# A decoder block on one core: the MLP's first quads placed inside the end of cross attention, and the experts' first work inside the end of the MLP

## The chip, the core and the metric

The kernel runs on one core of a Trainium2 chip. The metric is the device time in microseconds (us) of one execution; the median of the runs is compared. A core has five engines that run side by side, each through its own list of instructions in order: PE (TensorE, matrix products), DVE (VectorE), ACT (ScalarE), POOL (GpSimd) and SP (SyncE, which here only starts transfers). They wait for each other on semaphores.

## What is computed

The input x has 64 batches of 128 rows of 128 numbers. The reference is three residual parts one after the other:

```
x = x + latent_attention(layernorm(x))
x = x + xattn(layernorm(x), ctx)       # inside: y = ln(y + self_attention(y)); y = ln(y + cross_attention(y, ctx))
                                       #         y = ln(y + gelu(y @ ffW1 + b1) @ ffW2 + b2)
x = x + experts(layernorm(x))          # 16 experts, the best 6 by a router, gates normalized
```

The expert part computes all 16 products of each batch, 128x128 by 128x2048, and sums them with gates that are zero for the ten experts not chosen.

## The kernel before

X (the residual), Y (the inner y of xattn) and T (the normalized rows of the expert part, transposed) stay on the chip for all 64 batches. The work runs in stages, each a software pipeline written out by hand for every engine: a step function is called with a step number, and works on different items at different offsets from it.

**Pairs.** The attention stages go by pairs of batches. The second attention stage has 64 pairs, 0 to 31 for self and 32 to 63 for cross attention (`NP` is 32). In step g the offsets of `AHEAD` mean: `norm` and `proj` of pairs g+3 and g+2, `score` of g+1 (row maxima, L730), `soft` of g (transposed scores and exp, L649), `vals` of g-1 (L538), `tran` of g-2 (transposes back, L556, L590; DVE divides, L741; ACT copies, L689), `outp` of g-3 (output product, L580; DVE adds, L762, and takes statistics; POOL normalizes, L860 to L872, the last of which writes Y and counts `done`). Past step 60 the front offsets have nothing left, and the steps become sparse: step 63 holds the last `soft`, step 64 the last `vals`, step 65 the last `tran`, step 66 the last `outp`.

**Quads.** The MLP goes by 16 quads of four batches (`NQ` is 16). `pipeline` calls steps -2 to 18, with steps 4 to 13 in a loop. In step s: POOL copies Y of quad s+2 into a buffer `yb` (L945); PE transposes quad s+1 (L954) and ACT copies that to `yT`; PE makes the first product of quad s in four chunks (L967), ACT applies Gelu to each (L1002), PE makes the second product (L989), ACT adds the bias (L1014); PE transposes quad s-1 back (L960); DVE adds, normalizes and updates X (L1020 to L1072), with the reciprocal roots on POOL (L932, L934); for quad s-2 DVE makes the normalized rows of the expert part (`t2`, L1057); for quad s-3 PE transposes them (L973), ACT copies them (L1008, L1009), PE makes the router's product (L982) and DVE writes the logits L (L1066).

**Experts.** For each batch n, PE makes four products of 512 columns (two groups of two, L1178 and L1184, each 512 columns taking two instructions), into four banks; two sets of banks alternate. ACT scales eight experts' results by their gates (L1206), POOL adds these up (L1223 to L1229), DVE multiplies and adds the other eight (L1256) and the sum of POOL, and SP stores the result. The gates of a quad are 14 small stages on DVE (`gate_stage`, L1112 to L1159) with an Exp on ACT (L1190) between. Quads 0 and 1 get theirs before the first batch, the others between the batches. POOL copies each quad's rows from T into `tb` (L1213) for PE.

**What orders the stages.** Every engine ends the pair steps before it begins the MLP, and waits for `done` of all 64 pairs. All four end the MLP and wait for the logits of all 16 quads before they begin the experts. The lines are L1326 to L1330 for DVE and the same for PE (L1349 to L1353), ACT (L1368 to L1372) and POOL (L1388 to L1392).

**Shared memory.** The MLP's `yb`, `yT` and `oT` lie in V, whose four slots belong to pairs s modulo 4; `hT` lies in P0, which holds the exps of even pairs; the experts' `tb`, `sc` and `padd` lie in P0 too. PE's outputs of the stages share the eight banks SS, PB (B0 and B1), B2 and B3.

## Time and profile before

| | us |
|---|---|
| median of 3 runs | 1405.65 (1401.29 to 1407.12) |
| profiled execution | 1408.78 |
| its span from first to last instruction | 1406.8 |
| PE busy | 1238.5 (88%) |
| DVE busy | 1183.8 (84%) |
| ACT busy | 986.8 (70%) |
| POOL busy | 794.4 (56%) |

The page of the profile gives each engine's busy time, a strip of 40 slices of the span with busy shares in tenths, the chain of work that ended last, and the costliest groups. The timeline gives single instructions in order of time. A row of it has start and duration in us, the engine, the line of the kernel, the operation with what it writes and reads, and in brackets how long the engine had been idle before it and who released it. Equal neighbours are merged, with their count and the time from the first start to the last end. "PEclk" is the clock that PE was granted, 1.00 being 2.4 GHz and 0.50 being 1.2 GHz.

### The profile page before, as it was taken

The numbers are of one execution on the slowest core, as the hardware profiler recorded it, in microseconds if no ns is written. First come the engines' busy times: TensorE is split into PE (matmuls) and PEld (weight loads), VectorE is DVE, ScalarE is ACT, GpSimd is POOL, SyncE is SP. The second block draws the span as 40 slices with busy tenths as digits, with TensorE's granted clock in tenths as the row PEclk, the third lists the DMA queues.
The fourth block names the chain that finished last, engine by engine and source line by source line (L and its number), as shares of the span: only waits on it lengthen the run. The fifth ranks groups of instructions, "written<-read, shape, count | busy, mean of one in ns | idle before, by whom it ended". The sixth has DMA issues, their size and how long they took to land.

```text
span 1406.8 us, 51112 instructions
## 1 busy us (share of the span) xinstructions
PE 1238.5 (88%) x19272; PEld 828.6 (59%) x19272; DVE 1183.8 (84%) x3002; ACT 986.8 (70%) x1912; POOL 794.4 (56%) x1252
## 2 busy tenths in 40 slices
PE   3888888985799999999999999997899969999998
PEld 2666666663577777777777777775455543333333
DVE  3899999984799999998888888883487769999998
ACT  1888888884588888888888888883445436565564
POOL 3888888861256666664444444445233326667666
PEclk9999999997699999999999999997899989999999
DMA  7200000000000000000000000000000000000000
GB/s 166 68 3 3 3 3 3 3 3 1 2 3 3 3 3 3 3 3 13 17 17 13 17 17 13 17 7 2 0 1 0 0 0 10 20 17 18 19 17 23
DMA packets 25707, 18.92 MB, mean 13 GB/s; under 512 B 3888, under 2 KB 22816, under 8 KB 25504
## 3 DMA queue, kind: packets, MB, share of 16 engines
q1 hardware_dynamic: 25504, 16.00, 4.3%
q8 instruction: 153, 2.51, 0.7%
q14 instruction: 50, 0.41, 0.1%
HBM read 11.80 MB, written 4.19 MB: 11 GB/s over the span
## 4 chain that ended last, share of the span: by engine, by line
PE 37%; issue 21%; DVE 21%; POOL 12%; ACT 7%; POOLq 1%; DVEq 1%; SPq 0%; ACTq 0%; DMA 0%
DVE V L1256 7%; PE B L226 5%; PE SS L967 4%; PE B L989 4%; DVE negm L730 3%; PE PB L568 3%; PE PB L255 2%; PE PB L287 2%; ACT QKT L718 2%; PE B L550 2%; POOL r L868 2%; POOL rstdc L825 2%; DVE O L1236 2%; PE PB L290 2%; PE B L279 2%
## 5 line engine op out<-in xcount | busy, mean ns | idle before, releaser
L730 DVE TENSOR_REDUCE negm<-SS 128x8 bf16<-128x1024 f32 (+1 forms) x256 | 302.4, 1181 | 39.2 <-PE SS L507 37.2
L860 POOL TENSOR_TENSOR r<-r,mvc 128x256 f32<-128x256 f32 x64 | 39.2, 612 | 214.6 <-DVE mvc L812 214.6
L515 PE MATMUL SS<-mT,sel 32*128 32x128 bf16 (+1 forms) x2048 | 153.4, 225 | 0.7 <-ACT T L649 0.6
L519 PE MATMUL SS<-QKT 32*128 32x128 f16 (+1 forms) x2048 | 146.1, 217 | 0.0
L1223 POOL TENSOR_TENSOR P<-P 128x512 f32<-128x512 f32 x64 | 81.0, 1266 | 67.6 <-ACT P L1206 67.6
L507 PE MATMUL SS<-QKT 32*128 32x128 f16 (+1 forms) x2048 | 102.1, 217 | 17.8 <-DVE negm L730 10.0
L519 PEld LDWEIGHTS SS<-QKT 32*128 32x128 f16 (+1 forms) x2048 | 111.9, 113 | 0.2
L515 PEld LDWEIGHTS SS<-mT,sel 32*128 32x128 bf16 (+1 forms) x2048 | 107.9, 112 | 2.1 <-issue 1.0
L507 PEld LDWEIGHTS SS<-QKT 32*128 32x128 f16 x2048 | 72.7, 93 | 46.4 <-DVE negm L730 30.4
L1206 ACT ACTIVATE P<-B,gate 128x128 f32<-128x128 f32 x256 | 70.2, 412 | 34.7 <-PE B L1178 34.7
L358 DVE SCALAR_TENSOR_TENSOR T<-T,causal 128x1024 f32<-128x1024 f32 x64 | 85.5, 1358 | 0.0
L358 DVE SCALAR_TENSOR_TENSOR P<-P,causal 128x1024 f32<-128x1024 f32 x64 | 84.7, 1345 | 0.0
L649 ACT ACTIVATE T<-SS,maskbias 120x1024 f32<-120x1024 f32 x64 | 71.5, 1117 | 17.9 <-PE SS L519 15.8
L649 ACT ACTIVATE P<-SS,maskbias 120x1024 f32<-120x1024 f32 x64 | 71.5, 1117 | 15.8 <-PE SS L519 13.7
L1206 ACT ACTIVATE P<-SS,gate 128x128 f32<-128x128 f32 x256 | 69.2, 381 | 14.4 <-PE SS L1178 14.4
L652 ACT ACTIVATE P<-SS 128x1024 f32<-128x1024 f32 x64 | 65.9, 1029 | 13.2 <-PE SS L519 13.2
L652 ACT ACTIVATE T<-SS 128x1024 f32<-128x1024 f32 x64 | 65.9, 1029 | 10.9 <-PE SS L519 10.9
L538 PE MATMUL B<-T,V 128*32 128x128 f32 (+1 forms) x2048 | 71.2, 280 | 0.5 <-ACT OT L658 0.5
L538 PE MATMUL B<-P,V 128*32 128x128 f32 (+1 forms) x2048 | 71.5, 281 | 0.0
L1184 PE MATMUL PB<-w_e,P 128*128 128x512 f32 x128 | 61.6, 604 | 9.8 <-DVE V L1256 9.8
L718 ACT ACTIVATE QKT<-PB 128x1024 f16<-128x1024 f16 x64 | 65.2, 1018 | 3.0 <-PE PB L623 3.0
L833 POOL TENSOR_TENSOR xn<-X,mv 128x256 f32<-128x256 f32 x32 | 19.6, 613 | 79.8 <-DVE mv L772 79.4
(218 smaller groups left out, 3894.5 us busy)
## 6 DMA issues: line engine op xcount, KB each, us to landing
out_dram<-O SPq DMA_DIRECT2D x64, 64.0 KB, 1.5
cx<-in_ctx SPq DMA_DIRECT2D x32, 120.0 KB, 2.1
mask_rows<-in_mask_Bx1xS2x_bk SPq DMA_DIRECT2D x1, 960.0 KB, 12.3
w_f<-in_L_xattn_ffW SPq DMA_DIRECT2D x2, 256.0 KB, 3.3
X<-in_x SPq DMA_DIRECT2D x1, 256.0 KB, 2.9
gb<-in_L_xattn_g SPq DMA_DIRECT2D x3, 64.0 KB, 5.3
gb<-in_L_xattn_b SPq DMA_DIRECT2D x3, 64.0 KB, 6.4
id<-in_c_ident SPq DMA_DIRECT2D x1, 64.0 KB, 2.5
```

The costliest lines, as they stand in the source:

```text
L358: v.scalar_tensor_tensor(z, z, P_LO, causal[:].unsqueeze(1).broadcast_to([128, 2 * NG, 128]), ALU.max, ALU.min).then_inc(m["clip"].sem, 1)
L507: mm = pe.matmul(SS[:, j % 2, h, 0:nk], QKT[r, 1 - p, b, 0, h, :], QKT[r, 1 - p, b, 1, h, 0:nk], start=not cross(1), stop=(not cross(1) or ...
L515: pe.matmul(SS[0:nkt, 2 + j % 2, h, :], sel[r, NG * bt + h, 0:nkt], mT[r, :], start=True, stop=False)
L519: mm = pe.matmul(SS[0:nkt, 2 + j % 2, h, :], QKT[r, p, bt, 1, h, 0:nkt], QKT[r, p, bt, 0, h, :], start=False, stop=True)
L538: mm = pe.matmul(B2[32 * c:32 * c + 32, b * 256 + g2 * 128:b * 256 + (g2 + 1) * 128], V[0:nk, (p4 + 3) % 4, 8 * b + 4 * g2 + c, 16 * i:16 ...
L649: act.activation(o, src, ACT.Exp, bias=maskbias[:, bass.ds(2 * (s - NP) + b, 1)], scale=SCALE_X).then_inc(pa["exp"].sem, 1)
L652: act.activation(o, src, ACT.Exp, scale=SCALE_X).then_inc(pa["exp"].sem, 1)
L718: act.activation(QKT[:, p, 1].rearrange("r t g k -> r (t g k)"), B0h.rearrange("r t g k -> r (t g k)"), ACT.Copy).then_inc(pa["qkB"].sem, 1)
L730: v.tensor_reduce(negm[:, 2 * u:2 * u + 2, NG * b:NG * b + NG], SS[:, 0:2, :, 0:nk], AX, ALU.max, negate=True).then_inc(pa["max"].sem, 1)
L1206: ins = act.activation(sc[:, m % 2, x, :], bank(m % 2, ex // 4)[:, ex % 4 * D:(ex % 4 + 1) * D], ACT.Copy, scale=gate[:, m // QW % 3, m % ...
L1223: po.tensor_tensor(padd[:, b2], sc[:, b2, 0:4], sc[:, b2, 4:8], ALU.add).then_inc(e["p1"].sem, 1)
L1256: v.scalar_tensor_tensor(total, src, gate[:, s % 3, b, x:x + 1], (X[:, n, :], psum3[:, b2])[x] if x < 2 else total, ALU.mult, ALU.add).the ...
```

## The change

It moves work in the program of each engine across the two borders; no product, reduction or copy is added or dropped, and no transfer moves.

At the first border, `pipeline` is replaced by calls of `mlp_steps` placed by hand. PE splits pair step 63 after its second slot (`part` 0 and 1) and puts MLP step -1 (transposes of quad 0) between the halves; it splits step 65 after L580 and puts MLP step 0 (transposes of quad 1, both products of quad 0) before the last L590. Then come step 66, a wait for `took` of pair 63, and MLP step 1. ACT puts MLP step -1 in the middle of pair step 63 and MLP step 0 between pair steps 64 and 65. POOL copies quad 0 before pair step 63, quad 1 before 64, quad 2 after 64, and waits for all `done` only before MLP step 1. DVE waits for the first two cross pairs before MLP step 1 and for all before MLP step 2.

At the second border, DVE puts the first four gate stages of quad 0 before MLP step 16, the other ten inside step 17 (between the statistics and `t2` of quad 15), the first four of quad 1 before step 18 and its other ten after it. PE puts the products of batch 0 and the first half of batch 1 (`moe_pe(-1, 1)`, 12 matmul instructions) between MLP steps 16 and 17. ACT puts the Exp of quad 0 before step 16, the scaling of batch 0 before step 18. POOL copies the rows of quads 0 and 1 before and after step 16.

The core of the diff (the split of the pair steps by `part` leaves their bodies as they were, only indented under conditions):

```diff
+        def pair_steps(eng, step, first, last, part=None, only=KINDS):
             for g in range(first, last):
-                step(eng, g % 4, lambda d, g=g: g + d >= NP, *(g + d if 0 <= g + d < 2 * NP else None for d in AHEAD))
+                step(eng, g % 4, lambda d, g=g: g + d >= NP,
+                     *(g + d if 0 <= g + d < 2 * NP and kind in only else None for kind, d in zip(KINDS, AHEAD)), part)
 
...
-        def pipeline(eng, step, ahead, behind):
-
-
-            head = -ahead
-            first = behind + (behind + ahead) % 2 + (ahead % 2)
-            first += first % 2
-            last = (NQ - ahead) // 2 * 2
-            for s in range(head, first):
+        def mlp_steps(eng, step, first, last):
+            for s in range(first, last):
                 step(eng, s, s % 2, lambda d, s=s: 0 <= s + d < NQ)
-            with eng.Fori(first // 2, last // 2) as t:
+
+        def mlp_loop(eng, step):
+            with eng.Fori(2, 7) as t:
                 for p in range(2):
                     step(eng, 2 * t + p, p, lambda d: True)
-            for s in range(last, NQ + behind):
-                step(eng, s, s % 2, lambda d, s=s: 0 <= s + d < NQ)
...
-        def mlp_dve_step(v, s, p, runs):
+        def mlp_dve_step(v, s, p, runs, beside=None):
...
+            if beside is not None:
+                beside()
...
+        def moe_rows(po, t):
+            po.wait_ge(e["yd"].sem, e["yd"].at(2 * QW * (t - 1)))
+            po.tensor_copy(tb[:, t % 2], T[:, QW * t:QW * t + QW, :]).then_inc(e["tb"].sem, 1)
...
+        def gate_stages(v, t, first, last):
+            for k in range(first, last):
+                gate_stage(v, k, t)
+
         def moe_dve(v):
-            for t in range(2):
-                for k in range(NGATE):
-                    gate_stage(v, k, t)
             for n in range(B):
...
             pair_steps(v, dve_pair, NP - 4, NP + 4)
             pair_loop(v, dve_pair, True)
             pair_steps(v, dve_pair, 2 * NP - 4, 2 * NP + 3)
+
+            v.wait_ge(pa["done"].sem, pa["done"].at(NP + 2))
+            mlp_steps(v, mlp_dve_step, 1, 2)
             v.wait_ge(pa["done"].sem, pa["done"].at(2 * NP))
-            pipeline(v, mlp_dve_step, 2, 3)
+            mlp_steps(v, mlp_dve_step, 2, 4)
+            mlp_loop(v, mlp_dve_step)
+            mlp_steps(v, mlp_dve_step, 14, NQ)
+
+            v.wait_ge(f["l"].sem, f["l"].at(2))
+            gate_stages(v, 0, 0, 4)
+            mlp_steps(v, mlp_dve_step, NQ, NQ + 1)
+            mlp_dve_step(v, NQ + 1, (NQ + 1) % 2, lambda d: d < -1, lambda: gate_stages(v, 0, 4, NGATE))
+            gate_stages(v, 1, 0, 4)
+            mlp_steps(v, mlp_dve_step, NQ + 2, NQ + 3)
+            gate_stages(v, 1, 4, NGATE)
             v.wait_ge(f["l"].sem, f["l"].at(NQ))
             moe_dve(v)
 
...
-            pair_steps(pe, pe_pair, -3, 2 * NP + 3)
-            pe.wait_ge(pa["done"].sem, pa["done"].at(2 * NP))
-            pipeline(pe, mlp_pe_step, 2, 3)
+            pair_steps(pe, pe_pair, -3, 0)
+            pair_steps(pe, pe_pair, 0, 2 * NP - 1)
+
+            pair_steps(pe, pe_pair, 2 * NP - 1, 2 * NP, 0)
+            pe.wait_ge(pa["qkB"].sem, pa["qkB"].at(2 * NP))
+            mlp_steps(pe, mlp_pe_step, -1, 0)
+            pair_steps(pe, pe_pair, 2 * NP - 1, 2 * NP, 1)
+            pair_steps(pe, pe_pair, 2 * NP, 2 * NP + 1)
+            pair_steps(pe, pe_pair, 2 * NP + 1, 2 * NP + 2, 0)
+            pe.wait_ge(pa["exp"].sem, pa["exp"].at(8 * NP))
+            pe.wait_ge(pa["O"].sem, pa["O"].at(2 * NP))
+            mlp_steps(pe, mlp_pe_step, 0, 1)
+            pair_steps(pe, pe_pair, 2 * NP + 1, 2 * NP + 2, 1)
+            pair_steps(pe, pe_pair, 2 * NP + 2, 2 * NP + 3)
+            pe.wait_ge(pa["took"].sem, pa["took"].at(2 * NP))
+            mlp_steps(pe, mlp_pe_step, 1, 4)
+            mlp_loop(pe, mlp_pe_step)
+            mlp_steps(pe, mlp_pe_step, 14, NQ + 1)
+
+            pe.wait_ge(f["h"].sem, f["h"].at(NHC * NQ))
+            pe.wait_ge(f["o"].sem, f["o"].at(NQ))
+            pe.wait_ge(f["r"].sem, f["r"].at(NQ))
+            moe_pe(pe, -1, 1)
+            mlp_steps(pe, mlp_pe_step, NQ + 1, NQ + 3)
             pe.wait_ge(f["l"].sem, f["l"].at(NQ))
-            moe_pe(pe)
+            moe_pe(pe, 1, B)
 
...
-            pair_steps(act, act_pair, 2 * NP - 4, 2 * NP + 3)
-            act.wait_ge(pa["done"].sem, pa["done"].at(2 * NP))
-            pipeline(act, mlp_act_step, 2, 3)
-            act.wait_ge(f["l"].sem, f["l"].at(NQ))
-            moe_act(act)
+            pair_steps(act, act_pair, 2 * NP - 4, 2 * NP - 1)
+
+            pair_steps(act, act_pair, 2 * NP - 1, 2 * NP, 0)
+            act.wait_ge(pa["PV"].sem, pa["PV"].at(2 * (2 * NP - 2)))
+            mlp_steps(act, mlp_act_step, -1, 0)
+            pair_steps(act, act_pair, 2 * NP - 1, 2 * NP, 1)
+            pair_steps(act, act_pair, 2 * NP, 2 * NP + 1)
+            mlp_steps(act, mlp_act_step, 0, 1)
+            pair_steps(act, act_pair, 2 * NP + 1, 2 * NP + 3)
+            mlp_steps(act, mlp_act_step, 1, 4)
+            mlp_loop(act, mlp_act_step)
+            mlp_steps(act, mlp_act_step, 14, NQ)
+
+            moe_exp(act, 0)
+            mlp_steps(act, mlp_act_step, NQ, NQ + 2)
+            moe_act(act, 0, 1)
+            mlp_steps(act, mlp_act_step, NQ + 2, NQ + 3)
+            moe_exp(act, 1)
+            moe_act(act, 1, B)
 
...
-            pair_steps(po, pool_pair, 2 * NP - 4, 2 * NP + 3)
+            pair_steps(po, pool_pair, 2 * NP - 4, 2 * NP - 1)
+
+            po.wait_ge(pa["done"].sem, pa["done"].at(NP + 6))
+            po.wait_ge(pa["PV"].sem, pa["PV"].at(2 * (2 * NP - 3)))
+            mlp_steps(po, mlp_pool_step, -2, -1)
+            pair_steps(po, pool_pair, 2 * NP - 1, 2 * NP)
+            po.wait_ge(pa["PV"].sem, pa["PV"].at(2 * (2 * NP - 2)))
+            mlp_steps(po, mlp_pool_step, -1, 0)
+            pair_steps(po, pool_pair, 2 * NP, 2 * NP + 1)
+            mlp_steps(po, mlp_pool_step, 0, 1)
+            pair_steps(po, pool_pair, 2 * NP + 1, 2 * NP + 3)
             po.wait_ge(pa["done"].sem, pa["done"].at(2 * NP))
-            pipeline(po, mlp_pool_step, 2, 3)
-            po.wait_ge(f["l"].sem, f["l"].at(NQ))
+            mlp_steps(po, mlp_pool_step, 1, 4)
+            mlp_loop(po, mlp_pool_step)
+            mlp_steps(po, mlp_pool_step, 14, NQ)
+
+            po.wait_ge(f["o_ps"].sem, f["o_ps"].at(NQ))
+            po.wait_ge(f["t"].sem, f["t"].at(2))
+            moe_rows(po, 0)
+            mlp_steps(po, mlp_pool_step, NQ, NQ + 1)
+            moe_rows(po, 1)
+            mlp_steps(po, mlp_pool_step, NQ + 1, NQ + 3)
             moe_pool(po)
```

## Rows read from the trace of the kernel before

**Rows 1.** The strip of the page: granted TensorE clock, 40 slices, tenths.

```profile
PEclk9999999997699999999999999997899989999999
```

**Rows 2.** Windows: PE, PEld, DVE, ACT, POOL busy, PEclk, DMA share, GB/s.

```profile
960.00:964.00 4.00, 3.36 (x51) 2.59 (x50) 1.16 (x5) 1.99 (x3) 3.48 (x6) 0.55 0.02 4
...
976.00:980.00 4.00, 2.83 (x14) 2.19 (x13) 2.12 (x8) 0.38 (x1) 0.67 (x2) 0.82 0.01 2
...
1040.00:1107.40 67.40, 64.71 (x253) 35.77 (x252) 53.33 (x202) 32.60 (x57) 23.82 (x35) 1.00 0.00 0
...
1148.00:1152.00 4.00, 1.11 (x4) 0.71 (x4) 3.86 (x13) 0.77 (x2) 0.45 (x1) 0.51 0.00 0
...
1184.00:1199.00 15.00, 14.31 (x33) 5.77 (x32) 15.00 (x62) 8.72 (x33) 10.23 (x14) 1.00 0.06 17
```

**Rows 3.** Timeline of all engines, end of cross attention.

```profile
961.50 0.72 POOL L872 TENSOR_TENSOR Y<-r,gb 128x256 f32<-128x256 f32 x1
...
961.70 0.69 PE L590 MATMUL PB<-id,O 128*128 128x128 f32 x2
...
977.40 0.59 DVE L741 TENSOR_TENSOR O<-B,rden 128x256 f32<-128x256 f32 x1
...
978.96 0.71 PE L580 MATMUL B<-w_o,XO 128*128 128x128 f32 x4 [0.47 <-ACT XO L689]
...
979.81 0.42 DVE L762 TENSOR_TENSOR r<-B,Y 128x256 f32<-128x256 f32 x1 [0.56 <-PE B L580]
...
983.30 0.61 POOL L860 TENSOR_TENSOR r<-r,mvc 128x256 f32<-128x256 f32 x1
...
986.60 0.72 POOL L872 TENSOR_TENSOR Y<-r,gb 128x256 f32<-128x256 f32 x1
```

**Rows 4.** Timeline, first quads of the MLP.

```profile
988.19 1.09 PE L954 MATMUL PB<-id,V 128*128 128x128 f32 x4 [8.51 <-POOL Y L872]
...
989.41 0.61 POOL L945 COPY V<-Y 128x512 f32<-128x512 f32 x1 [0.77 <-PE PB L954]
...
990.98 5.36 PE L967 MATMUL SS<-V,w_f 128*128 128x512 f32 x8
...
1001.04 3.60 PE L967 MATMUL SS<-V,w_f 128*128 128x512 f32 x8
...
1004.48 3.60 PE L989 MATMUL B<-P,w_f 128*128 128x512 f32 x8
...
1005.02 1.38 DVE L1047 TENSOR_SCALAR nb<-rb,mv,rs 128x128 f32<-128x128 f32 x4 [1.55 <-POOL rs L934]
```

**Rows 5.** Timeline, last quads of the MLP.

```profile
1119.62 1.06 POOL L945 COPY V<-Y 128x512 f32 x1
...
1150.08 1.11 PE L973 MATMUL PB<-id,t 128*128 128x128 f32 x4 [3.98 <-DVE t L1057]
...
1154.39 1.12 DVE L1057 TENSOR_SCALAR t<-X,mv8b,rs4b 128x128 f32<-128x128 f32 x4 [1.54 <-POOL rs4b L934]
...
1159.78 0.23 DVE L1066 TENSOR_TENSOR L<-PB,b_r 128x64 f32<-128x64 f32 x1 [4.14 <-PE PB L982]
```

**Rows 6.** Timeline, first gates and products of the experts.

```profile
1160.77 3.75 PE L1178 MATMUL SS<-w_e,P 128*128 128x512 f32 x4 [1.04 <-DVE L L1066]
...
1164.56 0.40 DVE L1112 MAX8 t<-L 128x8 f32<-128x16 f32 x4
...
1165.41 2.15 ACT L1206 ACTIVATE P<-SS,gate 128x128 f32<-128x128 f32 x8
...
1165.86 0.21 DVE L1128 TENSOR_REDUCE g<-le 128x4 f32<-128x64 f32 x1
...
1167.66 1.27 DVE L1155 TENSOR_TENSOR g<-g 128x4 f32<-128x4 f32 x1
...
1169.11 0.34 DVE L1256 SCALAR_TENSOR_TENSOR V<-SS,gate,X 128x128 f32<-128x128 f32 x1
...
1170.35 0.35 DVE L1256 SCALAR_TENSOR_TENSOR V<-SS,gate,psum 128x128 f32<-128x128 f32 x1 [0.90 <-POOL psum L1229]
```

More of the change, by code:

```diff
@@ L459, in pool_mla, with latent_attention @@
                                  ).then_inc(m["xn"].sem, 1)
-        def latent_attention(eng, step):
-            for g in range(-3, NP + 2):
+        def latent_attention(eng, step, first, last):
+            for g in range(first, last):
                 step(eng, g, *(g + d if 0 <= g + d < NP else None for d in (3, 2, 1, 0, -1, -2)))
@@ L722, in dve_pair @@
+        def dve_pair(v, p4, cross, norm, proj, score, soft, vals, tran, outp, part):
             p = p4 % 2
@@ L784, in dve_pair @@
+            if part != 0:
+                if score is not None:
+                    top(2)
+            if proj is not None and part != (1 if score is None else 0):
                 s = proj
@@ L1165, in bank, with moe_pe @@
             return (B0[:], B1f, B2[:], B3[:])[c]
-        def moe_pe(pe):
-            for n in range(-1, B):
+        def moe_pe(pe, first, last):
+            for n in range(first, last):
                 m = n + 1
@@ L1190, in moe_exp, with moe_act @@
             act.activation(le[:], le[:], ACT.Exp).then_inc(e["ex"].sem, 1)
-        def moe_act(act):
-            moe_exp(act, 0)
-            moe_exp(act, 1)
-            for m in range(B):
+        def moe_act(act, first, last):
+            for m in range(first, last):
                 if m % QW == 2 and m // QW + 2 < NQ:
```

541 lines of the change are left out of this document (270 added, 271 removed).

## The prediction

> **What bounds the kernel now.** I read the strip of the page first, then windows, then the timeline at the two borders. The strip shows the granted clock below 0.9 in five slices, 10 and 11 at an earlier border, and 28, 29 and 33, which hold the two borders that the change touches (949.6 to 1020 and 1125 to 1161) [rows 1]. Inside the stages there is nothing for this change to win: in the MLP's loop PE is busy 64.71 of 67.40 us, and in the experts DVE is busy 15.00 of 15.00 with PE at 14.31 [rows 2]. At the borders it is otherwise. At the first, the last pair runs alone through PE, ACT, DVE and POOL: POOL normalizes it from 983.30 to 987.32 while PE has had nothing since 979.67 (L580 from 978.96), and only then do the quads start, at 988.19 [rows 3, 4]. At the second, PE waits 3.98 us for `t2` of quad 14, DVE 4.14 us for the router's product of quad 15, and the two first gate groups stand wholly between the logits (1160.01) and the experts' first multiply-add (1169.11) [rows 5, 6]. So the time is a chain of stages, and what counts is how much earlier each stage's bound engine gets its first work: PE for the MLP (mark A: L967 of quad 1, 1001.04), DVE for the experts (mark B: the first L1256, 1169.11). A shift at A is carried through the loop, as PE is its bound, and a shift at B to the end.
>
> **First border, step by step.** The edits on DVE's pair body change no order. The waits added on POOL and ACT (`PV`, early `done`) are on work over 10 us old and cost nothing; behind them stand outputs 60 and 61 and quad 0's copy. SP keeps its order, and no DMA moves.
>
> 1. POOL's copy of quad 0 stands behind output 59, which ends at 962.22 [rows 3]; it takes 0.61 [rows 4]. PE comes to the transposes at 961.70, where L590 stood. It waits until 962.9 and transposes for 1.09 at the low clock [rows 3, 4]: 964.0, 2.3 us late. Behind it are the values of pairs 62 and 63, the chain of the tail, so `O` of pair 63 (L741, end 977.99) comes at 980.3.
> 2. PE then waits for that `O` (the new wait; outputs of quad 0 and the output of pair 63 stand behind it), and runs MLP step 0. The products take, from the start of L967 to the end of L989, 7.04 us at full clock (1001.04 to 1008.08); at the low clock the first L967 took 5.36 in place of 3.60, 1.76 more. With quad 1's transposes (a half of 1.09, or all of it) L989 ends at 988.0 or 990.2 [rows 4].
> 3. The output of pair 63 now comes behind: ACT's bias (0.7) and copy (0.4), then L580 to the end of L762, 1.27 (978.96 to 980.23) [rows 3]. Together 2.4: 990.4 or 992.6.
> 4. MLP step 1: transposes of quads 2 and 0, 1.1 together at full clock, then mark A at 991.5 or 993.7, against 1001.04. **Gain 9.5 or 7.3.**
> 5. POOL: statistics 1.5 after L762's start (990.0), normalizing 4.0 (983.30 to 987.32), roots 1.35: DVE's L1047 of quad 0 at 996.9, against 1005.02, a gain of 8.1 or 5.9 [rows 3, 4]. That is less than PE's, so DVE begins the MLP 1.4 us behind. It has (67.40 - 53.33) / 7, 2.0 us, to spare in each quad [rows 2] and catches up. Quad 3's copy follows at 997.5, a microsecond before PE wants it.
>
> I take 8.0: between the two clocks, with a little for DVE.
>
> The clock is the unknown. It had fallen in the window 960 to 964 (0.55) and stood at 0.82 in 976 to 980, after which PE ran dry and lost it again [rows 2]. PE gets dense work at 980.4 instead, so the higher clock is the likelier. The Trainium skill, "TensorE: Matmul & The Clock Gate", "HAM oscillation", ties the fall to idle gaps between bursts. This trace does not quite agree: the clock fell in a window with PE busy 3.36 of 4.00 [rows 2]. By the page, filling gaps could only help, and the border would be worth 9.5; by the row, it may stay low beside the sparse work, 7.3.
>
> **Second border.** Steps up to 15 are as before.
>
> 1. DVE's first four gate stages take 1.3 (1164.56 to 1165.86) [rows 6] and go where it waited 1.7 us before step 16. Cost 0. Exp of quad 0 with its table load goes to the idle ACT; it makes L1008 of quad 13 about 0.4 late, covered by DVE's later need of it.
> 2. PE's 12 instructions before quad 14's transposes take 12 x 0.43 (14.31 / 33) = 5.2 [rows 2]. PE was idle 3.98 there [rows 5], so L973 starts at 1151.8 instead of 1150.08; with the clock kept, both it and L982 are then quick, and the logits of quad 14 (needed at 1155.4) are there. Cost 0. If the clock falls in them, as it did in 1148 to 1152 (0.51) [rows 2], they take up to 5 us more, of which 2 are covered: cost 0 to 3.
> 3. DVE's ten gate stages of quad 0 take 3.25 with the 1.1 that L1155 lost (1.27 against about 0.15 for so small an operation), 2.2 without [rows 6]. DVE was idle 1.54 there [rows 5]: `t2` of quad 15 starts 0.7 to 1.7 late; I take 0.9.
> 4. ACT scales batch 0 (2.15) [rows 6] once gate 0 is there, at about 1155.4, so it is free at 1157.6 for L1008 of quad 15, which PE has ready then: 0 to 0.5 late.
> 5. From the start of that `t2` to the last logits is 5.39 (1154.39 to 1159.78) [rows 5] at the low clock; with the clock kept 1.5 less. Logits at 1161.0 or 1159.5.
> 6. Only quad 1's last ten stages are left: 3.25 [rows 6]. Mark B at 1164.4 or 1162.9, against 1169.11, and the wait of 0.90 for POOL's sum behind it [rows 6] goes as well, since that sum was made early. **Gain 5.6 or 7.1.**
>
> What is late next: PE must have batch 1 ready 3.4 us after mark B. It starts batch 2's first half when the logits are there, about as early as before (1160.77, 3.75 at the low clock) [rows 6], and finishes batch 1's bank at 1165.8, against 1166.4 wanted. It just holds. I take 6.5.
>
> POOL's copies of rows and quads now meet other DVE work. One that met DVE took 1.06 instead of 0.61 [rows 4, 5]: 0.45 each, off the path in two cases of three. In a sentence apart: the Trainium skill, "SBUF — State Buffer", says that VectorE with two SBUF inputs and GpSimd exclude each other for whole instructions; L1155's 1.27 agrees [rows 6], and by that rule quad 0's gates, which now run beside POOL's roots, would lose another microsecond, a sum of 13.5 instead of 14.5.
>
> **Sum.** 8.0 + 6.5 = 14.5 us from the profiled execution's 1408.8: 1394.3. That execution was 3.1 above the median of the runs, so by the median: 1405.65 - 14.5 = 1391.2. Ends of the terms: gains 7.3 + 5.6 to 9.5 + 7.1, that is 1389 to 1393.
>
> **Rivals.**
>
> A. The clock stays at 1.2 GHz in both inserted stretches, and what stands behind them is late: DVE's 5.9 at the first border, and 5.6 less 2.5 at the second. Gain 9: **1396.7**. For it: the fall with PE at 3.36 of 4.00 [rows 2]. Against: 0.82 before the stretch at the first border, 1.00 until 1148 at the second.
>
> B. One border pays and the other nothing, for a wait takes the place of the one removed. The likeliest is the second: PE's 12 instructions hold quad 14's transposes, these hold quad 15's, and ACT's scaling, which waits for gate 0, stands before its copies. About 7 us: **1398.7**. For it: three engines pass quad 15 on one after the other, so each lateness adds. Against: 1.54 to 4 us of idling at each place [rows 5].
>
> C. It does not do what it says: output 63 stands behind 7 us of products, so `done` of the last pair slips (987.3 before, 995.5 by step 5), and POOL's roots and copies for the MLP stand behind that. If it slips past 1003, DVE starts the MLP at the old time and then bounds it, and at the other border the last logits slip by as much as the gates save. **1405**. Against: step 5 leaves DVE 8 us early.
>
> D. Slower. PE enters the experts at the low clock and does not get it back: a batch then costs PE 8 x 0.87 = 6.9 instead of 3.75, 3.2 us each. The gain is gone after five batches at the low clock, and with seven it is 8 us slower: **1413**. Against: before, the clock was back after the first eight instructions. For it: L1178 now starts earlier against the DVE that frees its banks.
>
> **Chances.** Forecast 0.60, A 0.20, B 0.11, C 0.04, D 0.05. The range reaches from the forecast's fast end (1389, less about 4 for the scatter of the runs, 1401.29 to 1407.12) to just above B: 1384.5 to 1399.5; C, D and a part of B are outside. A measurement of this kernel tells about 0.5%, 7 us, from no change: faster means under 1398.6. That is the forecast, A and half of B, 0.86; within, 0.09; slower, 0.05.
>
> **What would show it.** In the profile after: L954 of quad 0 near 963 and L590 behind it near 964; L967 of quad 0 from about 981 with 3.60 us (forecast) or 5.36 (A); A at 990 to 994; still 9.6 us for each quad of the loop. At the other border, relative to L1014 of quad 15: 12 instructions of L1178 and L1184 in about 5.2 us; last logits at about the old distance; the first L1256 some 3.3 us behind them instead of 9.3, with no wait for POOL's sum; DVE 15.00 of 15.00 in the experts. Wrong would be DVE falling behind in the MLP's loop, or PE as the last to come in the first batches.

## The result, and the profile after

| | before | after |
|---|---|---|
| median of the runs, us | 1406.38 (1401.29 to 1407.21, 4 runs) | 1389.84 (1387.65 to 1390.02, 4 runs) |
| ratio, with 95% interval | | 0.990 [0.988, 0.9921] |
| profiled execution | 1408.78 | 1389.88 |
| its span | 1406.8 | 1387.8 |
| mark A, first product of quad 1 | 1001.04 | 987.21 |
| mark B, first multiply-add of the experts | 1169.11 | 1151.08 |

The change takes 16.5 us off the median (the interval of the ratio is 11 to 17 us), and 19.0 off the profiled span: 13.83 stand at mark A, 18.03 at mark B, and the last 0.97 come behind it. Three executions below are far off, two of after_split_sum (2305.54 and 6067.91 us) and one of before beside them (3908.29); no trace shows why, and they are left out. Line numbers have moved: the MLP's products are L971 and L993 (before L967 and L989), its transposes L958, L964 and L977, the experts' products L1184 and L1190, their multiply-adds L1259, the tail of cross attention uses L581, L592, L746 and L767 for L580, L590, L741 and L762, and the gate stages L1145, L1151, L1155 and L1161 were L1139, L1145, L1149 and L1155.

The strip of the page, granted clock in tenths, to be laid beside [rows 1]: the dips of slices 28 and 29, the first border, are gone; 10, 11 and 33 are as they were or nearly so.

```profile
PEclk9999999997599999999999999999999989999999
```

Timeline of all engines, end of cross attention and first quads of the MLP (start, duration, engine, line, operation, and in brackets the idle time before and its releaser), against [rows 3, 4]:

```profile
963.08 1.09 PE L958 MATMUL PB<-id,V 128*128 128x128 f32 x4 [1.12 <-issue]
963.96 0.63 PE L592 MATMUL PB<-id,O 128*128 128x128 f32 x2
...
975.71 0.59 DVE L746 TENSOR_TENSOR O<-B,rden 128x256 f32<-128x256 f32 x1
...
976.87 3.60 PE L971 MATMUL SS<-V,w_f 128*128 128x512 f32 x8
980.30 3.60 PE L993 MATMUL B<-P,w_f 128*128 128x512 f32 x8
...
985.80 0.42 DVE L767 TENSOR_TENSOR r<-B,Y 128x256 f32<-128x256 f32 x1 [8.25 <-PE B L581]
...
987.21 3.60 PE L971 MATMUL SS<-V,w_f 128*128 128x512 f32 x8
...
990.61 0.73 POOL L881 TENSOR_TENSOR Y<-r,gb 128x256 f32<-128x256 f32 x1
...
992.90 0.61 DVE L1051 TENSOR_SCALAR nb<-rb,mv,rs 128x128 f32<-128x128 f32 x1 [3.28 <-POOL rs L938]
```

The 8.5 us in which PE had nothing [rows 4] before the quads now hold quad 0's products, at 3.60 for eight instead of 5.36. The price is seen on DVE: the last pair's output waits 8.25 us behind them, and POOL ends that pair at 991.34, 4.0 later than before. Nobody needed it earlier: the MLP's loop is as long as before (table below).

Timeline of the second border, against [rows 5, 6]:

```profile
1128.20 0.69 ACT L1018 ACTIVATE V<-B,b_f 128x512 f32<-128x512 f32 x1 [3.64 <-PE B L993]
...
1133.21 3.76 PE L1184 MATMUL SS<-w_e,P 128*128 128x512 f32 x4
1136.76 2.46 PE L1184 MATMUL B<-w_e,P 128*128 128x512 f32 x4
1139.06 1.88 PE L1190 MATMUL SS<-w_e,P 128*128 128x512 f32 x4
...
1141.49 1.12 DVE L1063 TENSOR_SCALAR t<-X,mv8b,rs4b 128x128 f32<-128x128 f32 x4
...
1142.55 1.06 PE L986 MATMUL PB<-w_r,QKT 128*128 128x16 f32 x8 [1.18 <-ACT T L1013]
...
1145.59 1.89 PE L986 MATMUL PB<-w_r,QKT 128*128 128x16 f32 x8 [1.49 <-ACT T L1013]
...
1147.52 0.23 DVE L1072 TENSOR_TENSOR L<-PB,b_r 128x64 f32<-128x64 f32 x1 [2.33 <-PE PB L986]
...
1148.36 0.78 DVE L1145 SCALAR_TENSOR_TENSOR g<-g 128x4 f32<-128x4 f32 x1
...
1151.08 0.34 DVE L1259 SCALAR_TENSOR_TENSOR V<-SS,gate,X 128x128 f32<-128x128 f32 x1
1151.34 0.34 DVE L1259 SCALAR_TENSOR_TENSOR V<-SS,gate,psum 128x128 f32<-128x128 f32 x1
```

The first multiply-add stands 3.56 us behind the last logits (9.33 before), and the second one has no bracket: POOL's sum is no longer waited for. But the twelve products took from 1133.21 to 1140.94, 7.7 us, the first group at the low clock.

Windows of after (PE, PEld, DVE, ACT, POOL busy, granted clock, DMA share, GB/s), for the clock before and in these products and for the experts:

```profile
1130.00:1134.00 4.00, 2.55 (x10) 2.21 (x10) 3.38 (x20) 1.42 (x4) 1.88 (x4) 0.64 0.02 4
1134.00:1138.00 4.00, 4.00 (x6) 1.69 (x5) 3.86 (x11) 0.00 (x0) 1.65 (x2) 0.51 0.00 0
...
1200.00:1215.00 15.00, 14.31 (x33) 5.73 (x33) 15.00 (x62) 8.71 (x34) 10.27 (x13) 1.00 0.06 18
```

### The profile page after: what moved, and what is told of

Same layout as the page of the kernel before. It is cut to its first block, busy times and chain, and to the rows that moved or that the text cites. A ratio compares the mean times of both kernels' runs of the same rounds, so it can differ in the third digit from the quotient of the medians.

```text
span 1387.8 us, 51117 instructions
## 1 busy us (share of the span) xinstructions
PE 1232.3 (89%) x19272; PEld 824.0 (59%) x19272; DVE 1184.1 (85%) x3002; ACT 986.9 (71%) x1912; POOL 797.2 (57%) x1252
## 4 chain that ended last, share of the span: by engine, by line
PE 38%; DVE 21%; issue 21%; POOL 11%; ACT 7%; POOLq 1%; DVEq 1%; SPq 0%; ACTq 0%; DMA 0%
DVE V L1259 7%; PE B L226 5%; PE B L993 4%; PE SS L971 4%; DVE negm L734 3%; PE PB L569 3%; PE PB L255 2%; ACT QKT L722 2%; PE PB L287 2%; DVE O L1238 2%; PE B L550 2%; POOL r L877 2%; POOL rstdc L832 2%; PE PB L290 2%; DVE QK L792 2%
## 5 line engine op out<-in xcount | busy, mean ns | idle before, releaser
L654 ACT ACTIVATE T<-SS 128x1024 f32<-128x1024 f32 x64 | 65.9, 1029 | 11.2 <-PE SS L519 11.2
L1190 PE MATMUL PB<-w_e,P 128*128 128x512 f32 x128 | 61.8, 605 | 8.8 <-DVE V L1259 8.7
```

The costliest lines, as they stand in the source:

```text
L654: act.activation(o, src, ACT.Exp, scale=SCALE_X).then_inc(pa["exp"].sem, 1)
```

## The experiments

Six stretches between seven marks, the same in every kernel, say where time goes: the last row maximum of pair 63 (DVE), the end of `O` of that pair, A, the last bias of the MLP (ACT, quad 15), the last logits, B, and the end. From the timelines of the profiled executions, one for each kernel, in us, with the start of the first stretch ahead:

| kernel | last max at | to `O` 63 | to A | to bias | to logits | to B | to end |
|---|---|---|---|---|---|---|---|
| before | 956.81 | 21.18 | 23.05 | 140.99 | 17.75 | 9.33 | 237.69 |
| before_look | 957.26 | 17.53 | 22.73 | 141.00 | 17.74 | 9.33 | 237.91 |
| after | 957.01 | 19.29 | 10.91 | 140.99 | 19.32 | 3.56 | 236.72 |
| first_border_only | 955.14 | 19.34 | 10.91 | 140.99 | 17.75 | 9.34 | 237.93 |
| second_border_only | 954.21 | 19.01 | 22.71 | 140.99 | 18.52 | 3.55 | 236.81 |
| transposes_late | 955.52 | 17.87 | 12.32 | 140.99 | 19.33 | 3.56 | 236.71 |
| before_with_filler | 954.30 | 18.42 | 22.76 | 141.00 | 17.74 | 9.34 | 237.74 |
| gates_only | 956.55 | 18.87 | 10.90 | 140.99 | 18.51 | 6.97 | 237.71 |
| tail_filled | 955.17 | 15.88 | 12.31 | 140.99 | 18.38 | 3.55 | 236.72 |
| experts_reworked | 956.44 | 19.25 | 10.91 | 140.99 | 19.97 | 0.24 | 220.10 |
| after_again | 956.71 | 19.35 | 10.90 | 141.00 | 19.38 | 3.55 | 236.81 |
| after_split_sum | 955.24 | 20.77 | 10.91 | 141.00 | 18.37 | 3.28 | 219.33 |
| all_reworked | 956.90 | 15.87 | 12.32 | 140.99 | 20.10 | 0.26 | 236.66 |
| all_reworked_split | 955.24 | 15.87 | 12.32 | 140.99 | 19.98 | 0.26 | 218.74 |

The third stretch is 140.99 or 141.00 in all of them: PE bounds the MLP's loop, and what is won at A is carried through it whole.

### One border at a time

Each kernel has one half of the change and the other border as before. Nothing is left out. The core of the first, against the kernel after:

```diff
-            mlp_steps(pe, mlp_pe_step, 14, NQ + 1)
-            ...
-            moe_pe(pe, -1, 1)
-            mlp_steps(pe, mlp_pe_step, NQ + 1, NQ + 3)
+            mlp_steps(pe, mlp_pe_step, 14, NQ + 3)
             pe.wait_ge(f["l"].sem, f["l"].at(NQ))
-            moe_pe(pe, 1, B)
+            moe_pe(pe, -1, B)
```

and likewise on DVE, ACT and POOL. The second has the end of cross attention and the start of the MLP from the kernel before in the same way.

> Only the first border of the change: the MLP's first steps between the pair steps; gates, rows and products of the experts begin after all logits, as before. Theory (two separate gains, 13.8 us at the first border as the trace after shows it from 1001.04 to 987.21, some 5 at the second): 11.5 to 14 us under before, ratio 0.990 to 0.992; the granted clock comes back near 967 in the tail of cross attention, and from the bias of quad 15 (L1018) to the first multiply-add of the experts it is 27 us as in the kernel before. Rival (my prediction's sizes, 8 and 6.5): 8 us under before.

Measured: 1394.45 (1393.39 to 1396.19), ratio 0.994 [0.9916, 0.9963] to a before of 1403.62 measured beside it: 9.2 us less.

> Only the second border: gates, rows and the first 12 products between the MLP's last quads; the MLP starts after the last pair, as before. Theory: 4 to 5.5 us under before (22.9 us from the bias of quad 15 to the first multiply-add in place of 27.1, and 0.9 for POOL's sum), ratio 0.996 to 0.997. Rival (the two borders depend on each other, for instance through the clock's phase): the products run at 2.4 GHz here, in 5.2 us, and the gain is 6.5 to 7.

Measured: 1399.21 (1393.52 to 1402.94), ratio 0.9964 [0.9946, 0.9982]: 4.4 less.

Each border pays by itself, and together they make 13.6, against 16.5 and 15.2 (below) for the whole. The first misses its 11.5 to 14: that was taken from the profiled before, whose tail was unusually long (below). `O` 63 to A is 10.91 with the first border and 22.71 to 23.05 without: 11.8 or a little more. Some 1.4 of it may be given back in the tail (below). That leaves 10.4 against the measured 9.2, within the scatter of the tail and of the last maximum (954.21 to 957.26). The second border came as expected (4 to 5.5). The second border gives 5.8 from logits to B and takes back 0.8 to 1.6 before the logits. How much, depends on the clock in the twelve products. Timeline of PE in second_border_only:

```profile
1141.11 1.96 PE L1184 MATMUL SS<-w_e,P 128*128 128x512 f32 x4
1142.91 1.88 PE L1184 MATMUL B<-w_e,P 128*128 128x512 f32 x4
```

Here the same two groups take 3.7 from start to end, where after needed 6.0, and the logits come 0.8 earlier relative to the last bias (18.52 against 19.32).

### Who brings the clock back in the tail

The tail ran 1.9 us faster after than before, though work had been put into it. Windows of before, then of before_look (the same kernel again), then of after:

```profile
964.00:968.00 4.00, 4.00 (x72) 3.21 (x64) 0.00 (x0) 1.88 (x3) 2.06 (x3) 0.50 0.01 2
968.00:972.00 4.00, 3.78 (x36) 2.95 (x36) 2.08 (x7) 1.50 (x2) 0.28 (x1) 0.50 0.01 4
```

```profile
964.00:968.00 4.00, 4.00 (x82) 3.13 (x75) 0.00 (x0) 1.93 (x4) 2.30 (x4) 0.65 0.01 2
968.00:972.00 4.00, 2.87 (x62) 2.25 (x64) 1.93 (x7) 1.84 (x3) 1.14 (x3) 1.00 0.01 4
```

```profile
964.00:968.00 4.00, 4.00 (x75) 3.12 (x77) 0.00 (x0) 1.71 (x4) 3.18 (x5) 0.59 0.00 0
968.00:972.00 4.00, 3.12 (x69) 2.42 (x62) 1.71 (x6) 2.44 (x4) 0.00 (x0) 1.00 0.00 0
```

In the profiled before the clock returned only in 976 to 980 [rows 2]. In after it was back by 968. Was that the change, which fills a gap with transposes, or the execution? Two kernels ask it. transposes_late moves quad 0's transposes from the tail to just ahead of its products:

```diff
-            pair_steps(pe, pe_pair, 2 * NP - 1, 2 * NP, 0)
-            pe.wait_ge(pa["qkB"].sem, pa["qkB"].at(2 * NP))
-            mlp_steps(pe, mlp_pe_step, -1, 0)
-            pair_steps(pe, pe_pair, 2 * NP - 1, 2 * NP, 1)
+            pair_steps(pe, pe_pair, 2 * NP - 1, 2 * NP)
...
-            mlp_steps(pe, mlp_pe_step, 0, 1)
+            mlp_steps(pe, mlp_pe_step, -1, 1)
```

> The whole change, but the transposes of quad 0 (MLP step -1 on PE and ACT) stand directly before MLP step 0 and not inside pair step 63. Theory A (these transposes close a gap, and that is why the granted clock came back near 967 instead of 976): without them the clock comes back near 976, O of pair 63 comes 1.5 to 2 us later than in the kernel after though PE no longer waits 1.1 us for POOL, mark A another 0.6 later: 2 to 3 us slower than after, near 1392. Theory B (the moment at which the clock comes back has nothing to do with them): the clock is back near 967, and the kernel is 1 to 2 us faster than after, near 1388.5.

Measured: 1389.74 (1387.24 to 1391.77), ratio 0.9906 [0.9881, 0.993].

before_with_filler leaves the kernel before as it is and puts four transposes, whose result is thrown away, into the gap of the last pair's step:

```diff
             slot(1)
+            if soft is not None and score is None:
+                for c in range(4):
+                    pe.transpose(SS[:, 0, c, :], id32[:], id32[:])
```

> The kernel before with four transposes of the identity into a free bank, put in the pair steps that have a soft but no score (the first ones of which there is none, and step 63), behind the second slot: the same place and size as the transposes of quad 0, and nothing else moved. Theory A (PE's activity there brings the clock back early): the clock is back near 967, the tail up to done of pair 63 is 2 to 3 us shorter, and the time 2 to 3 us under before, near 1403.5. Theory B: the clock comes back near 976 as before, and the time is that of before or up to 1 us over it.

Measured: 1403.35 (1401.81 to 1408.36), ratio 1.0003 [0.9988, 1.0019].

before_look is the kernel before once more, for its profile:

> The kernel before again, for a second profile of it. Theory (the granted clock's return in the tail of cross attention falls now here, now there, with nothing in the kernel changed): from the last row maximum to O of pair 63 it takes something else than the 21.2 us of the first profile, between 18 and 21.5, and everything between mark A and the bias of quad 15 is 140.99 us again. Rival (the kernel's order fixes where the clock returns): 21.2 again.

Measured: 1405.28, span 1403.5.

It was the execution. Without the transposes in the tail the clock came back as early (17.87), in the unchanged kernel too (17.53), and four thrown-away transposes left the time of before where it was. So 21.18 in the profiled before was an unlucky tail, 3.65 above the other profiled execution of the same kernel. The Trainium skill, "TensorE: Matmul & The Clock Gate", "What's actually happening", calls the number of matmuls that run cold "run-variable"; the two windows of one kernel agree. Such differences would make a good part of the scatter of before, which was not shown. By one profile of each, the transposes cost 1.4 in the tail (19.3 against 17.9) and save 1.41 later (12.32 against 10.91): 30.20 and 30.19 from the last maximum to A. That the two agree so well is chance, for the six kernels with the tail of after took 18.87 to 20.77 there. By the times (1389.74 against 1389.84) the place of the transposes is worth nothing that these runs can tell.

### The gates without the products

gates_only keeps the early gates and rows, but moves PE's twelve products and ACT's first scaling behind the last logits. Nothing is left out.

```diff
-            mlp_steps(pe, mlp_pe_step, 14, NQ + 1)
-            ...
-            moe_pe(pe, -1, 1)
-            mlp_steps(pe, mlp_pe_step, NQ + 1, NQ + 3)
+            mlp_steps(pe, mlp_pe_step, 14, NQ + 3)
             pe.wait_ge(f["l"].sem, f["l"].at(NQ))
-            moe_pe(pe, 1, B)
+            moe_pe(pe, -1, B)
```

> The whole change, but PE makes the experts' first 12 product instructions after all logits, as before, and ACT scales batch 0 behind them; gates and rows stay early. Theory (PE's products had to move as well: from the last logits to the end of batch 0's product 8 instructions at 1.2 GHz and the rest take 7 to 8 us, so DVE would wait for PE where it waited for the gates): from the last logits to the first multiply-add some 7.5 us in place of 3.56, the logits themselves 1 us earlier: 2.5 to 3.5 us slower than after, near 1393. Rival (the gates alone held the experts back and the products cost what they save, since they bring 1.6 us of lateness between the bias and the logits of quad 15): the time of after within 1 us, 1390.

Measured: 1373.95 by the median of seven, against 1403.55. Neither expectation has such a time. The executions are of two kinds: five between 1371.75 and 1377.21 (the ratio on record, 0.9787 [0.9759, 0.9816], is of these alone), and two, the profiled one among them, at 1392.54 and 1393.03. Among those two the account holds: by its row of the table the logits come 0.81 earlier than in after, B is 3.4 later behind them and the rest 1.0 longer, as PE now is the last to come. Timeline of DVE:

```profile
1152.79 0.35 DVE L1259 SCALAR_TENSOR_TENSOR V<-SS,gate,X 128x128 f32<-128x128 f32 x1 [4.62 <-PE SS L1190]
```

So the products seem to pay, 3 us, where the rest is equal; this compares two executions with those of after from another time. The logits stand at 18.51 here and at 18.52 in second_border_only, whose products ran at the high clock: there the products delayed nothing, and the 0.8 to 17.75 is what came with the early gates. In five executions the rest was not equal: something is worth another 19 us, and no theory so far had it. It became the main question.

### Two rhythms of the experts

experts_reworked feeds PE earlier still: batch 0's products ahead of quad 13's router product, batch 2's first half ahead of quad 15's, sixteen thrown-away transposes between, and all of quad 1's gates ahead of the last logits.

```diff
+            if beside is not None:
+                beside()
             if runs(-3):
...
+            mlp_pe_step(pe, NQ, NQ % 2, lambda d: 0 <= NQ + d < NQ, first_products)
...
+            for c in range(16):
+                pe.transpose(B1f[:, c % 4 * 128:(c % 4 + 1) * 128], id32[:], id32[:])
+            mlp_pe_step(pe, NQ + 2, (NQ + 2) % 2, lambda d: 0 <= NQ + 2 + d < NQ,
+                        lambda: moe_part(pe, 2, (2, 3)))
...
-            gate_stages(v, 1, 0, 4)
+            gate_stages(v, 1, 0, NGATE)
             mlp_steps(v, mlp_dve_step, NQ + 2, NQ + 3)
-            gate_stages(v, 1, 4, NGATE)
```

> The whole change, with the second border reworked: PE makes batch 0's products in its idle time inside MLP step 16 (before the router's product of quad 13), the first half of batch 1 after that, 16 transposes of the identity into a free bank where it would wait for t2 of quad 15, and batch 2's first half before the router's product of quad 15; DVE makes all gate stages of quad 1 before the last logits, with their Exp on ACT before quad 15's copies. Theory (what is left at this border is DVE's 3.5 us of gate stages behind the last logits, and PE at 1.2 GHz): the logits at most as late as in after, 0.3 us from them to the first multiply-add in place of 3.56, and 2.5 to 3.5 us less in all, near 1387. Rival (PE becomes the last: batch 1 and 2 are not there in time, and DVE waits for them what it saved): the first multiply-add 3 us earlier, but from it to the end 2 to 3 us longer, and the time of after.

Measured: 1369.26 by the median of six, ratio 0.9793 [0.9743, 0.9844]; four between 1367.34 and 1369.92, two at 1385.09 and 1385.76. The two are some 1.5 under the 1387 of the theory; no expectation had the four.

tail_filled is transposes_late with thrown-away transposes in PE's gaps of the last two steps of cross attention:

```diff
+                    if s == 2 * NP - 1:
+                        filler(6)
                     pe.wait_ge(pa["max"].sem, pa["max"].at(4 * s + 4))
...
             def slot(i):
+                if soft == 2 * NP - 1:
+                    filler((2, 4, 2, 2)[i])
```

> As transposes_late (quad 0's transposes directly before MLP step 0), with 16 transposes of the identity into a free bank in PE's waits of pair steps 62 and 63. Theory (the granted clock falls near 959 because PE has less to do, and the half clock stretches the tail): with the waits filled the clock stays at 1.00 or is low for a shorter stretch, from the last row maximum to O of pair 63 15.5 to 17 us in place of 17.9 to 19.3, and the time 1 to 2.5 us under transposes_late. Rival (the tail is bound by ACT's exps and the latencies between the engines, not by the clock, or the fillers themselves stand in the way): the same time or up to 1.5 us longer.

Measured: 1385.2 by the median of six, ratio 0.9842 [0.9801, 0.9883]; one execution at 1369.16, five between 1383.28 and 1385.86. Sixteen fillers do what four could not: the tail takes 15.88, against 17.87 without them. The five are 4 us under transposes_late, where 1 to 2.5 were expected; in the profiles 2.0 lie in the tail and 0.95 before the logits. Windows of tail_filled; in after the clock stands at 0.55 and 0.59 in the same two:

```profile
960.00:964.00 4.00, 4.00 (x102) 3.06 (x100) 0.06 (x1) 3.03 (x5) 3.69 (x7) 1.00 0.01 2
964.00:968.00 4.00, 2.86 (x58) 2.20 (x58) 1.94 (x7) 1.88 (x3) 2.42 (x6) 1.00 0.01 4
```

The profile of experts_reworked fell in the short kind. From B to the end it needs 220.10, against 236.72 in after, with the same 926 instructions on DVE. Its window, to be laid beside that of after above:

```profile
1200.00:1215.00 15.00, 15.00 (x36) 6.65 (x35) 15.00 (x65) 9.82 (x37) 11.52 (x15) 1.00 0.06 18
```

PE runs 36 products in 15 us instead of 33, DVE is full in both. So DVE's own operations must be shorter, and they are: from B to the end DVE is busy 231.55 us in after and 213.42 here, 18.1 less, as much as the stage and a little more. Groups of DVE and the first of POOL in the experts (line, operation, count, busy, mean ns, idle before), first of after, then of experts_reworked:

```profile
L1238 DVE SCALAR_TENSOR_TENSOR O<-V,epsT 128x128 f32<-128x128 f32 x60 | 32.6, 543 | 0.0
L1145 DVE SCALAR_TENSOR_TENSOR g<-g 128x4 f32<-128x4 f32 x13 | 13.7, 1057 | 0.0
L1165 DVE TENSOR_TENSOR gate<-graw,g 128x64 f32<-128x64 f32 x14 | 13.1, 933 | 0.0
...
L1259 DVE SCALAR_TENSOR_TENSOR V<-PB,gate,psum 128x128 f32<-128x128 f32 x30 | 10.1, 335 | 0.0
...
L1161 DVE TENSOR_TENSOR g<-g 128x4 f32<-128x4 f32 x14 | 2.0, 145 | 0.0
...
L1225 POOL TENSOR_TENSOR P<-P 128x512 f32<-128x512 f32 x55 | 69.9, 1271 | 55.7 <-ACT P L1210 55.6
```

```profile
L1241 DVE SCALAR_TENSOR_TENSOR O<-V,epsT 128x128 f32<-128x128 f32 x61 | 29.0, 475 | 0.0
...
L1163 DVE TENSOR_TENSOR g<-g 128x4 f32<-128x4 f32 x13 | 9.9, 758 | 0.0
...
L1167 DVE TENSOR_TENSOR gate<-graw,g 128x64 f32<-128x64 f32 x14 | 3.9, 281 | 0.0
...
L1147 DVE SCALAR_TENSOR_TENSOR g<-g 128x4 f32<-128x4 f32 x13 | 1.9, 145 | 0.0
```

An operation on four columns (L1145, L1147 there) takes 1057 ns in one and 145 in the other. The multiply-adds, which read one operand from the matmul's banks, take 335 in both. What grows most are operations with two inputs in SBUF, and the timeline of after shows with what:

```profile
1217.62 1.26 POOL L1225 TENSOR_TENSOR P<-P 128x512 f32<-128x512 f32 x1
```

```profile
1217.84 1.06 DVE L1145 SCALAR_TENSOR_TENSOR g<-g 128x4 f32<-128x4 f32 x1
```

DVE's begins 0.22 behind POOL's sum and ends with it, at 1218.90 and 1218.88. The Trainium skill, "SBUF — State Buffer", "SBUF: two separate sides", says that the two engines share a port pair that one of them locks for the whole of its instruction, against a VectorE operation with two SBUF inputs or in its two-port mode; these rows agree. All 14 of L1145 in this stage of after take 1.05 to 1.07 us and end with POOL's sum. But not every instruction of POOL does this, and there the measurement differs from the page. Quad 0's L1145 began 0.12 behind POOL's reciprocal root of four columns and was not held:

```profile
1139.79 1.04 POOL L938 TENSOR_TENSOR rs4b<-ve4b,neghalf 128x4 f32<-128x4 f32 x1
...
1139.91 0.16 DVE L1145 SCALAR_TENSOR_TENSOR g<-g 128x4 f32<-128x4 f32 x1
```

Which DVE operation meets the sum depends on how the engines stand to each other: in after it is L1145, while L1161 takes 145 ns; in experts_reworked the first is free, and the second, L1163 there, takes 758. They keep that standing from the first batches to the last. That makes two steady rhythms. No kernel was profiled in both; where an execution has no profile, its rhythm is read from its time alone, as the two kinds of one kernel are never less than 13 us apart. In the long one (236.7 us over 64 batches, 3.70 each) DVE waits for POOL at its gates and outputs and frees PE's banks late; in the short one (220.1, 3.44 each) PE is the bound, as eight of its products take 8 x 0.43 = 3.44.

If it is the length of the one sum that matters, splitting it must help, though it adds work to POOL. after_split_sum:

```diff
-                po.tensor_tensor(padd[:, b2], sc[:, b2, 0:4], sc[:, b2, 4:8], ALU.add).then_inc(e["p1"].sem, 1)
+                po.tensor_tensor(padd[:, b2, 0:2], sc[:, b2, 0:2], sc[:, b2, 4:6], ALU.add)
+                po.tensor_tensor(padd[:, b2, 2:4], sc[:, b2, 2:4], sc[:, b2, 6:8], ALU.add).then_inc(e["p1"].sem, 1)
```

> The kernel after, unchanged, beside the three that follow. It asks in which of the two rhythms of the experts this order of work runs. Theory P (VectorE and GpSimd exclude each other in the experts, and which of the two steady rhythms results is set by how an execution enters them): the kernel after enters with VectorE 3.3 us later than experts_reworked does, so nearly all executions take the slow rhythm, first multiply-add to the end 236.7 us, 1389.8 us in all; one or two executions in seven near 1373 would still be of that theory. Theory N (the fast rhythm belongs to kernels with another order of products, whatever the entry): none below 1385. A median near 1373 would say that the four runs of after so far were all of one kind by chance, and that the change is worth some 30 us where it hits the fast rhythm.

Measured: 1388.24 (1384.45 to 1389.77), ratio 0.9882 [0.986, 0.9904] to 1403.45: by the times never in the short rhythm, in eight executions of after by now.

> The kernel after with GpSimd's longest operation in the experts, the first sum of 128x512 (1.27 us), written as two of 128x256. Nothing is left out. Theory P: a VectorE gate operation waits as long as the one GpSimd operation that holds the shared path; with two of some 0.7 us each the waits of the gate operations (means of 0.5 to 1.06 us in the slow rhythm, against 0.15 to 0.75 in the fast one) shorten, VectorE is no longer full, and the fast rhythm comes in all or most executions: first multiply-add to the end 220 us, 1373 in all. Theory Q (what counts is GpSimd's total time, which grows by some 0.2 us a batch through the second instruction): the slow rhythm stays and gets longer by up to 0.2 us x 63 batches = 12 us, so 1390 to 1402.

Measured: four executions at 1366.4, 1371.36, 1371.36 and 1372.03, ratio 0.9761 [0.9737, 0.9784]. By their times all are in the short rhythm. Its window, and its groups:

```profile
1200.00:1215.00 15.00, 15.00 (x36) 6.65 (x35) 14.53 (x68) 9.04 (x34) 12.11 (x19) 1.00 0.06 18
```

```profile
L1239 DVE SCALAR_TENSOR_TENSOR O<-V,epsT 128x128 f32<-128x128 f32 x60 | 24.5, 408 | 0.0
...
L1165 DVE TENSOR_TENSOR gate<-graw,g 128x64 f32<-128x64 f32 x14 | 7.5, 534 | 0.0
...
L1145 DVE SCALAR_TENSOR_TENSOR g<-g 128x4 f32<-128x4 f32 x13 | 1.9, 146 | 0.0
...
L1225 POOL TENSOR_TENSOR P<-P 128x256 f32<-128x256 f32 x59 | 42.8, 725 | 32.8 <-ACT P L1210 31.3
```

POOL does more (12.11 of 15 instead of 10.27) and the stage is shorter, 219.33. DVE, full in both rhythms before, has 0.47 us free in 15. So it is not POOL's work in all that counts. That it is how long POOL holds the port at a stretch, 1.27 or 0.73, fits the rows: from B to the end DVE is busy 207.27 us, 6.2 less than in experts_reworked. But the split may also have shifted how the engines stand to each other, and no run separates the two.

The last two kernels put transposes_late, the fillers of tail_filled and the edits of experts_reworked together, the second with the split sum as well.

> The kernel after with the three edits together that paid alone: the transposes of the MLP's step -1 placed after the tail of cross attention, TensorE's gaps in that tail filled with transposes that are thrown away, and the products of the first batches placed ahead of the router's products, with all gates of quad 1 ahead of quad 15's. Nothing is left out. If the gains are independent: in the slow rhythm tail_filled took 1385.3 (4.5 less than after) and experts_reworked 1385.4 (4.4 less), so 1381 in the slow rhythm and 16.6 less, 1364.5, in the fast one; theory P expects the fast one in most executions, as in experts_reworked (4 of 6). If the tail decides the rhythm (Theory N'), its share would be that of tail_filled, 1 in 6, and the median 1381.

Measured: 1383.48 by the median of six, ratio 0.9816 [0.977, 0.9862]; four from 1382.56 to 1385.15, two at 1367.02 and 1369.16.

> The kernel all_reworked with the first sum in two halves as well. Theory P: the fast rhythm in every execution, 1364 to 1366, and the executions within 3 us of each other. Theory Q: as all_reworked in its slow rhythm plus up to 12 us, 1381 to 1393. If the split costs GpSimd more than it frees, GpSimd's 10.3 us of 15 in the experts is still no bound in the fast rhythm of 13.9, so nothing beyond 1 us is expected from that in Theory P.

Measured: 1365.83 (1365.02 to 1366.49), ratio 0.9731 [0.9715, 0.9747].

The gains of the long rhythm did not add: 1382.56 to 1385.15, where 1381 was expected. By the table, tail_filled already had the better clock before the logits (18.38 against 19.32), so the early products win 3.29 at B and lose 1.72 before it; the other 1.73 is a later last maximum, ahead of any stretch that a kernel here changed. With the split sum all five executions are, by their times, in the short rhythm and lie within 1.5 us, where before, measured beside them, spreads over 5.7: the best kernel of the study, 37.6 us under before, of which the change that was predicted is some 15.

## Why the prediction was right

It said 1391.2 and the median was 1389.84. By its steps, against the profiled pair:

First border, 8.0 expected, 13.8 found at A.

- Step 1: the transposes were expected at 962.9 with L590's successor behind them at 964.0; found 963.08 and 963.96. The consequence, `O` 63 at 980.3, was wrong: 976.30. This is the term that was mis-sized, by 4.0. The sum took the tail's clock from one execution, in which it came back later than in any other looked at. The transposes themselves cost 1.4 by the one pair of profiles above, not 2.3.
- Step 2: 7.7 from `O` to the end of the products at full clock; found 7.60 (976.30 to 983.90). Step 3: 2.4; found 2.32, to 986.22. Step 4: 1.1; found 0.99. From `O` to A that is 10.91, where the text gave 11.2 at the high clock and 13.4 at the low. The likelier clock was named rightly, but the 8.0 kept 1.5 back for the other and for DVE.
- Step 5: L1051 of quad 0 was to come 5.4 behind A and came 5.69. `done` slipped to 991.34, and DVE caught up in the loop.

Second border, 6.5 expected, 5.2 found (17.75 + 9.33 + 237.69 = 264.77 against 259.60).

- Step 2: quad 14's transposes were put at 1151.8, where 1146.10, the start of PE's idling [rows 5], plus 5.2 gives 1151.3; the cost is 0 by either. Twelve products in 5.2; found 7.7, since the clock had gone down in the window before them (0.64, PE busy 2.55 of 4.00). The bound of 0 to 3 more holds it, and second_border_only shows that it needn't happen. Step 3: `t2` of quad 15 0.9 late; found 13.29 behind the last bias instead of 12.36, 0.93. Quad 0's ten gate stages took 2.2 (1139.23 to 1141.42), with L1145 at 0.16 beside POOL's root (rows above): the microsecond that the rule on the shared port would have taken from them was not lost. That rule held against POOL's sums, in quad 1's gates 8 us later.
- Step 5: 5.39 from that `t2` to the logits; found 6.03. Quad 14's router product, held up by the twelve, stood in front of quad 15's transposes, and quad 15's own product ran at the low clock (1.89). That is rival B's mechanism, at 0.6 us instead of at 7.
- Step 6: 3.3 from logits to B; found 3.56. Of these, 1.76 are L1145, L1151 and L1155, and none of them was looked for: the L1155 of before, 1.27 there [rows 6], is L1161 now and took 0.16. The total came out because the lost time moved to other operations, which is luck. The wait for POOL's sum went: 0.9 expected, 0.97 found.

The two errors, +5.8 and -1.3, leave 4.5 between the forecast 14.5 and the profiled 19.0. Most of the 4.5 is the luck of one execution of before, whose tail was 3.65 above that of the other one, so the medians (16.5, and 15.2 in the repetition) lie near the sum: right partly because medians take that luck out. Rival A happened in half, in the second stretch alone; its first stretch ran at full clock. Rival C's slip was real, and harmless as step 5 said. Rival D: the first products of batch 2 did run low (3.78 at 1147.80), and the next group was back at 1.98. None of the rivals, and nothing in the text, had a second rhythm in the experts: "DVE is busy 15.00 of 15.00" was read as a bound that no change of order could touch.

## What to carry to other kernels

Full is not the same as minimal: before an engine's 100% is taken for a bound, compare the mean duration of one operation form with the shortest of the same shape, since a tiny operation that takes as long as another engine's big one is a wait that the profile books as work. Where two engines lock each other out, try to split the long operation, even at the price of more work. And of a border with a changing clock take two or three executions, not one, before a term of the sum rests on it: here the same tail took 17.53 or 21.18.

## What the runs showed of the hardware

- The experts stage settles in one of two steady rhythms, 236.7 or 220.1 us from B to the end, and by their times executions of the same kernel fall in either (gates_only 5 of 7, experts_reworked 4 of 6, tail_filled 1 of 6 and all_reworked 2 of 6 in the short one; before and after never). It came often with PE late (gates_only) and with PE early (experts_reworked), so what decides was not found. With the split sum all nine executions of two kernels had the time of the short one.
- A GpSimd addition of 128x512 took 1.27 us, one of 128x256 0.73, and two of the latter cost 0.19 more than one of the former. A VectorE operation with two inputs in SBUF that began under one of them ended with it or just behind (L1145, 14 of 14 in after); multiply-adds with an input in the matmul's banks kept 335 ns throughout. The one-input operation L1154 waited too (mean 497, and 227 in the short rhythm of experts_reworked). A GpSimd root of 128x4 (1.04 us) held nothing: L1145 took 0.16 beside it.
- The granted clock in the tail of cross attention came back between 964 and 968 or not before 976, in the same kernel. Sixteen thrown-away transposes kept it at 1.00 from 956 on in all three kernels that had them, and in the profiles the tail took 15.9 us with them and 17.87 without; with four in the kernel before it took 18.42, against 17.53 and 21.18 without them.
